# Five adjacency-quadrant sums moved into blocks three and four of the attention, half of the byte cast moved to GpSimd's transfers

**Profile.** One profiled execution on the slowest core, in us unless ns is written; L12 is line 12 of the kernel. 1 busy time (PEld: TensorE's weight loads), 2 busy tenths in 40 slices (PEclk: granted clock), 3 DMA queues, 4 the chain that ended last, 5 costly groups with the idle time before them and its releaser, 6 DMA issues.

```text
span 2368.5 us, 26710 instructions
## 1 busy us (share of the span) xinstructions
PE 2085.6 (88%) x9828; PEld 1032.3 (44%) x9828; DVE 1577.6 (67%) x1559; ACT 2009.8 (85%) x1100; POOL 78.1 (3%) x98
## 2 busy tenths in 40 slices
PE   6988887778777777689999999979989999999998
PEld 2333222222222222253333333334477888888886
DVE  6888776679778876776676767663356554544556
ACT  7999999999999999769999999944467767767777
POOL 0000000000000000000111111001100000000001
PEclk8999899999999999889999999989999999999999
DMA  7999654479997777818898988826657655565556
GB/s 249 355 343 332 268 196 183 183 262 341 327 336 271 288 289 292 293 76 323 328 351 331 353 327 312 320 71 231 248 185 242 204 165 146 143 200 144 146 173 191
DMA packets 208740, 593.18 MB, mean 250 GB/s; under 512 B 16752, under 2 KB 99056, under 8 KB 181648
## 3 DMA queue, kind: packets, MB, share of 16 engines
q1 hardware_dynamic: 195648, 544.35, 65.7%
q0 software_dynamic: 7296, 29.36, 3.4%
q10 hardware_dynamic: 5712, 18.35, 2.1%
HBM read 398.99 MB, written 193.00 MB: 250 GB/s over the span
## 4 chain that ended last, share of the span: by engine, by line
PE 39%; ACT 24%; issue 14%; DVE 12%; DMA 7%; SPq 3%; ACTq 0%; DVEq 0%; POOL 0%; POOLq 0%
PE psA L848 23%; ACT ring L918 12%; DVE ring L1167 8%; ACT ring L895 6%; ACT ring L927 5%; PE psA L684 5%; PE psB L804 5%; DMA early_in<-adj_scratch 3%; PE psB L690 2%; DMA adj_scratch<-mask 2%; DMA scores_scratch<-ring 1%; SPq L432 1%; PE psB L831 1%; SPq L439 1%; ACT adjr L1062 1%
## 5 line engine op out<-in xcount | busy, mean ns | idle before, releaser
L1167 DVE TENSOR_TENSOR ring<-ring,mask 128x2048 f32<-128x2048 f32 x384 | 862.4, 2287 | 287.2 <-ACT ring L927 150.0
L684 PE MATMUL psA<-ring,lhs 128*64 128x512 f32 x3072 | 722.0, 616 | 209.0 <-DVE ring L1167 189.9
L918 ACT ACTIVATE ring<-f_rows,f_half 128x2048 f32<-128x2048 f32 x382 | 743.2, 1989 | 29.1 <-PE psB L690 10.7
L848 PE MATMUL psA<-adjr,right 128*128 128x512 f32 x2688 | 622.2, 392 | 9.9 <-ACT adjr L1062 4.6
L1062 ACT ACTIVATE adjr<-adj 128x2048 fp32r<-128x2048 uint8 x252 | 465.3, 1910 | 167.3 <-PE psA L848 139.1
L848 PEld LDWEIGHTS psA<-adjr,right 128*128 128x128 f32 x2688 | 505.3, 189 | 118.0 <-ACT adjr L1062 4.6
L684 PEld LDWEIGHTS psA<-ring,lhs 128*64 128x64 f32 x3072 | 237.0, 141 | 673.3 <-issue 594.5
L895 ACT ACTIVATE ring<-ring 128x4096 f32<-128x4096 f32 x128 | 461.1, 3602 | 0.0
L690 PE MATMUL psB<-ring,ones 128*32 128x512 f32 x2048 | 246.2, 598 | 0.0
L684 PE MATMUL psB<-ring,lhs 128*64 128x512 f32 x1024 | 228.3, 598 | 12.7 <-DVE ring L1167 11.0
L927 ACT ACTIVATE ring<-ring 128x2048 f32<-128x2048 f32 x128 | 236.5, 1895 | 0.0
(11 more groups left out here) (133 smaller groups left out, 975.6 us busy)
## 6 DMA issues: line engine op xcount, KB each, us to landing
scores_scratch<-ring SPq DMA_DIRECT2D x64, 2048.0 KB, 8.1
ring<-scores_scratch SPq DMA_DIRECT2D x64, 2048.0 KB, 9.3
mask<-in_adjT SPq DMA_DIRECT2D x64, 1024.0 KB, 8.3
adj<-sums_scratch SPq DMA_DIRECT2D x240, 256.0 KB, 2.7
adj<-adj_scratch SPq DMA_DIRECT2D x96, 256.0 KB, 2.7
adj_scratch<-mask SPq DMA_DIRECT2D x64, 256.0 KB, 8.4
mask<-adj_scratch SPq DMA_DIRECT2D x64, 256.0 KB, 3.3
early_in<-adj_scratch SPq DMA_DIRECT2D x64, 256.0 KB, 4.3
```

The source lines that it names most:

```text
L684: mm = pe.matmul(acc[D * hh:D * hh + D, at], lhs[:, t, hh * D:(hh + 1) * D], ring[:, t, hh, at], start=first, stop=last, tile_position=(0, ...
L848: mm = pe.matmul(acc, w[:, g * STEPS + t, k], adjr[:, g, t], start=g + t + k == 0, stop=g == GROUPS - 1 and t == STEPS - 1 and k == 1)
L918: act.activation(ring[:, t, hh], f1, ACT.Tanh, bias=f2_half[:, ds(j * STEPS + t, 1), 2 * q + hh], scale=0.5).then_inc(tanh_done[t], 1)
L1167: dve.tensor_tensor(ring[:, t, hh], ring[:, t, hh], m, ALU.mult).then_inc(masked[t], 1)
```

**Old kernel.**

| | us |
|---|---|
| median of 3 runs (lowest, highest) | 2367.82 (2363.52, 2370.0) |
| the profiled execution, its span | 2370.22, 2368.5 |
| TensorE busy | 2085.6 (88%) |
| ScalarE busy | 2009.8 (85%) |
| VectorE busy | 1577.6 (67%) |
| casts to bytes on VectorE (L1293), 64 of 1221 ns each | 78.2 |
| mask multiplications on VectorE (L1167), 384 of 2287 ns each | 862.4 |
| tanh (L918), 382 of 1989 ns; exp of the first application (L895), 128 of 3602 ns | 743.2; 461.1 |
| bytes moved over the span | 593.18 MB, 250 GB/s |

**Computes.**

```python
Xw = einsum('hnd,hde->hne', Xh, W)                      # 4 heads of 64
f1 = einsum('hnd,hd->hn', Xw, V[:, 0, :, 0]); f2 = ...   # likewise with V[:, 1]
sig = sigmoid(f1[:, :, None] + f2[:, None, :])
att = masked_softmax(sig, adj != 0)                     # 4 x 4096 x 4096
Xa  = einsum('hij,hjd->hid', att, Xw)                   # first application
emb = mlp_block(batchnorm(Xa))
Y   = einsum('hij,hjd->hid', att, heads(emb))           # second application
x   = layernorm(x + mlp_block(elu(Y @ W.T)))
out = x @ weight[0]; p = x
for idx in range(1, 4):                                 # three hops
    p = adj @ p
    out = out + p @ weight[idx]
return layernorm(x + out)
```

**Modification.** VectorE's cast stays in block one alone. The second half of the adjacency is cast by 32 transfers from HBM to HBM that GpSimd issues, 28 of them in block two and four in block three, each released by a step's mask. Blocks two, three and four all load their masks as bytes. All five sums are made in blocks three and four, one unit in each turn of four steps (eight units in each block): the four quadrants are loaded at step 0, three sums made at step 1 and stored at step 2, and two with the bit flip made at step 3 and stored at the next step 0; the fifth sum shares the buffer of the first. What made sums in block four, in the product stage and in the first hop is gone, with the waits for it.

```diff
+def load_quarters(q):                     # SyncE
+    c, g = quarter_of(q)
+    if c == 0:
+        sp.wait_ge(converted[g // 2], 16 * 2 * STEPS)
+        sp.wait_ge(converted[2 + g // 2], 16 * 2 * STEPS)
+    for k in range(4):
+        sp.dma_start(quarter_in[:, k], bytes_of(k // 2, k % 2, c, g)).then_inc(quarters_read, 16)
+def store_sums(q, sums):
+    c, g = quarter_of(q)
+    for o in sums:
+        sp.wait_ge(quarters_summed, ITERS + SUMS * q + (1, 3, 2, 4, 5)[o])
+        sp.dma_start(sums_dram[o, c * GROUPS + g], sums8[o][:]).then_inc(sums_stored[o], 16)
+def sum_stage(b, j, t):
+    q = (b - PAIRS) * ITERS + j
+    if t == 0:
+        if q:
+            store_sums(q - 1, (3, 4))
+        load_quarters(q)
+    elif t == 2:
+        store_sums(q, (0, 2, 1))
...
                 sp.wait_ge(masked[t], 2 * it + 2)
-                if load:
-                    load_mask(at, ahead, t % 2)
+                if half < HALVES:
+                    if half and isinstance(then, int) and then % 2 == 0 and ahead == 0:
+                        sp.wait_ge(converted[then // 2], 16 * 2 * STEPS)
+                    load_mask(adj8_step(half, then, ahead), ahead, t % 2)
                 if t % 2:
                     spill(it, t)
+                if b >= PAIRS:
+                    sum_stage(b, j, t)
...
     def load_left(n, p, c):
...
-            if n == 0:
-                sp.wait_ge(sums_stored[LEFT[p]], sums_before(LEFT[p]) + 16 * SUM_UNITS)
...
     def load_xw(n, pair):
+        if r == 0:
+            for k in range(2):
+                sp.wait_ge(prod_stored[k], 16 * CHUNKS // 2)
...
-    for k in range(2):                    # ahead of the loads of the hops
-        sp.wait_ge(prod_stored[k], 16 * CHUNKS // 2)
...
+def sum_quarters(q, t):                   # VectorE
+    a11, a12, a21, a22 = [quarter_in[:, k].bitcast(I32) for k in range(4)]
+    to = [tile[:].bitcast(I32) for tile in sums8]        # sums8[4] is sums8[0]
+    if t == 1:
+        dve.wait_ge(quarters_read, 16 * ITERS + 16 * 4 * (q + 1))
+        ...
+        dve.tensor_tensor(to[0], a21, a22, ALU.add).then_inc(quarters_summed, 1)
+        dve.tensor_tensor(to[2], a11, a22, ALU.add).then_inc(quarters_summed, 1)
+        dve.tensor_tensor(to[1], a11, a12, ALU.add).then_inc(quarters_summed, 1)
+    elif t == 3:
+        dve.wait_ge(sums_stored[3], sums_before(3) + 16 * q)
+        dve.wait_ge(sums_stored[0], sums_before(0) + 16 * (q + 1))
+        dve.tensor_scalar(to[3], a22, ONE_OF_EACH, None, ALU.bitwise_xor)
+        dve.tensor_scalar(to[4], a11, ONE_OF_EACH, None, ALU.bitwise_xor).then_inc(flipped, 1)
+        dve.wait_ge(flipped, ITERS + q + 1)
+        dve.tensor_tensor(to[3], to[3], a12, ALU.add).then_inc(quarters_summed, 1)
+        dve.tensor_tensor(to[4], to[4], a21, ALU.add).then_inc(quarters_summed, 1)
...
-                sum_quarters(ch)          # product stage, and likewise in the first hop
...
+def convert(tile):                        # GpSimd
+    t = tile % STEPS
+    pool.dma_start(adj8_step(1, tile // STEPS, t), adjT[NT + tile].rearrange("p (h x) -> p h x", h=QUARTERS)
+                   ).then_inc(converted[tile // (2 * STEPS)], 16)
+tile = 0
+for b in (1, 2):
+    for j in range(ITERS):
+        for t in range(STEPS):
+            if tile < NT and (b == 1 and (j < ITERS // 2 or t < STEPS - 1) or b == 2 and t == 0):
+                pool.wait_ge(masked[t], 2 * (b * ITERS + j) + 2)
+                convert(tile)
+                tile += 1
```

More of the change, by code:

```diff
@@ L57 @@
 SUMS = 5
-EARLY = 3
 XW = 4
@@ L169, in gnn_kernel @@
     mixed = hop("mixed", [P, HALF_T, P])
-    quarter_in = placer(hop.at)("quarter_in", [P, 2, 4, STEPS * BANK], U8, 1)
     xw = hop("xw", [P, XW, CT, F])
@@ L174, in gnn_kernel @@
     adj8 = [hop(f"adj8_{g}", [P, STEPS * BANK], U8, 1) for g in (0, 1)]
-    sums8 = [hop(f"sums8_{o}", [P, STEPS * BANK], U8, 1) for o in (3, 4)]
     hop = placer(inv_at + 20 * 1024)
@@ L179, in gnn_kernel @@
     hopw = placer(inv_at + 12 * 1024)("hopw", [P, PAIRS, 4 * F])
-    early_sums = placer(mask_at)
-    early_in = early_sums("early_in", [P, 4, STEPS * BANK], U8, 1)
-    early8 = [early_sums(f"early8_{o}", [P, STEPS * BANK], U8, 1) for o in range(EARLY)]
+    spare = placer(mask_at)
+    quarter_in = spare("quarter_in", [P, 4, STEPS * BANK], U8, 1)
+    sums8 = [spare(f"sums8_{k}", [P, STEPS * BANK], U8, 1) for k in range(4)]
+    sums8.append(sums8[0])
     prd = placer(early_hop)
@@ L223, in gnn_kernel @@
         adj8_out = slots("adj8_out", STEPS)
+        converted = slots("converted", STEPS)
         tanh_done = slots("tanh_done", STEPS)
@@ L271, in gnn_kernel @@
         ln_small_done = sem("ln_small_done")
-        late_stored = slots("late_stored")
+        last_stored = sem("last_stored")
         cast_done = slots("cast_done", GROUPS)
@@ L292, in gnn_kernel, with quarter_of @@
         block = ctx.enter_context(nc.Block())
[L293 to L297, removed]
+        sums_stored = [*adj8_out, last_stored]
+        quarters_read, quarters_summed, flipped = adj_in[0], *adj8_ready[0:2]
         def sums_before(o):
-            return 16 * HALVES * ITERS + START if o < EARLY else 0
-        masks_read = 16 * 2 * ITERS
+            return 16 * ITERS + START if o < SUMS - 1 else 0
+        def quarter_of(q):
+            return q % QUARTERS, q // QUARTERS
+        masks_read = 16 * 3 * ITERS
         def unit(n, p, c):
             return (n * PRODUCTS + p) * QUARTERS + c
-        def summed_at(q):
-            return 1 + 2 * (q - CHUNKS)
         def bytes_of(rows, cols, c, g):
@@ L325, in gnn_kernel, with adj8_step, load_adj @@
         chunk_ps = [psA[:, s * 2 * BANK:(s + 1) * 2 * BANK] for s in range(2)]
+        def adj8_step(half, j, t):
+            span = QUARTERS * ITERS * P * STEPS
+            return adj8_dram[ds(half * span + j * (P * STEPS) + t + 1, span)].rearrange(
+                "(h p y) x -> p h y x", h=QUARTERS, y=STEPS)[0:P, :, 0]
         @block.sync
         def _(sp):
-            def load_adj(half, j, t, slot):
-                sp.dma_start(mask[:, slot], adjT[ds(half * NT + j * STEPS + t, 1)].rearrange("a p x -> p (a x)")
-                             ).then_inc(adj_in[t % STEPS], 16)
+            def load_adj(j, t, slot):
+                sp.dma_start(mask[:, slot], adjT[j * STEPS + t]).then_inc(adj_in[t], 16)
             sp.dma_start(v_sb[:], v12).then_inc(wv_in, 16)
@@ L367, in spill, with keep_bytes @@
                              ring[:, t].rearrange("p h i -> p (h i)")).then_inc(spilled[t], 16)
-            def read_adjacency(b, j, last):
-                half, it = b // PAIRS, b * ITERS + j
+            def keep_bytes(j):
+                last = j == ITERS - 1
                 for t in range(STEPS):
-                    sp.wait_ge(adj8_ready[t], half * ITERS + j + 1)
+                    sp.wait_ge(adj8_ready[t], j + 1)
                     if t < 2:
-                        load_adj(half, j, t + 2, t)
+                        load_adj(j, t + 2, t)
                     elif not last:
-                        sp.dma_start(mask[:, t - 2], adjT[ds(half * NT + j * STEPS + t + 2, 1)].rearrange(
-                            "a p x -> p (a x)")).then_inc(adj_in[t - 2], 16)
-                    sp.dma_start(adj8_step(half, j, t), mask8[:, t % 2].rearrange("p (h x) -> p h x", h=QUARTERS)
+                        load_adj(j + 1, t - 2, t - 2)
+                    sp.dma_start(adj8_step(0, j, t), mask8[:, t % 2].rearrange("p (h x) -> p h x", h=QUARTERS)
                                  ).then_inc(adj8_out[t], 16)
-                    if t % 2 == 0 and (t or not isinstance(j, int) or j):
-                        before = (it, t - 1) if t else (it - 1, STEPS - 1)
+                    if t % 2 == 0 and (t or j):
+                        before = (j, t - 1) if t else (j - 1, STEPS - 1)
                         sp.wait_ge(masked[before[1]], 2 * before[0] + 2)
@@ L387, in read_adjacency @@
                     if last and t > 1:
[L389 to L393, removed]
+                        sp.wait_ge(adj8_out[t - 2], 16 * ITERS + START)
+                        sp.wait_ge(adj8_out[t], 16 * ITERS + START)
+                        sp.wait_ge(masked[t], 2 * j + 2)
+                        load_mask(adj8_step(0, 0, t - 2), t - 2, t - 2)
+                    if t == 0 and j:
                         store_f1(j)
-                    if b == 0 and t == 3:
+                    if t == 3:
                         if j == 0:
@@ L400, in read_adjacency @@
                 if last:
-                    spill(it, STEPS - 1)
+                    spill(j, STEPS - 1)
+            def load_quarters(q):
[10 more added lines that the diff above has]
+                    sp.dma_start(sums_dram[o, c * GROUPS + g], sums8[o][:]).then_inc(sums_stored[o], 16)
@@ L403, in read_masks @@
+            def sum_stage(b, j, t):
[6 more added lines that the diff above has]
+                    store_sums(q, (0, 2, 1))
```

(136 more changed lines are left out.)

6 lines of the change are left out of this document (removed).

**Effect.** New time over old: 0.9884, so faster.

The changed kernel takes 2339.48 us (median of 4 runs, 2337.82 to 2342.91) where the kernel before takes 2367.36 us (2363.52 to 2370.0): 27.9 us less, a ratio of 0.9884 with a 95% interval of 0.9870 to 0.9898. The profiled execution has a span of 2336.0 us, 32.5 us less than that of before.

The account below looks back on a forecast made before the run. The prediction took ScalarE to pace the first application and TensorE the product stage. From 2368 us it took 10 for blocks three and four, added 4 for block two and took 8 for the first hop: 2354 us, range 2334 to 2376.

Parts of the forecast that it names:

- about 10 of the 17.7 us back: Blocks three and four: of ScalarE's 17.7 us of waits for late contractions and spills, about 10 us would be saved.
- the charge of 4 us for the conversion: Block two: casting transfers load the DMA engines more, so spills land later; 4 us added.
- The forecast's other side: Blocks two and three: slower casting transfers, late spills, masks and quadrants; ScalarE waits 1 us in 40 steps; about 2390 us.
- Both causes go: about 8 us: First hop: TensorE's waits of 4.6 us for a cast and 3.4 us for the right side vanish, about 8 us saved.
- so the sums that leave it give nothing more: Product stage: TensorE sets its pace, so removing VectorE's sums there saves nothing further.

**Why the prediction was right on the direction and on the cost of the conversion, and wrong on the size.**

The forecast was 2354 us, 14 us faster; the measured time is 2339.48 us, 27.9 us faster. The time lies in the range of 2334 to 2376 us, but the gain is twice the forecast. Two causes carry it. In the last of the four blocks of the first application VectorE no longer waits for quadrants of the adjacency to land in each pair of steps (-14.5 us). In the first hop, the first of the three products with the adjacency, neither a misplaced wait nor VectorE's sums hold TensorE any longer (-14.1 us).

Three steps of the forecast failed. The first hop was priced at the length of its waits, 8 us, and gave 14.1. The load of the f1 rows was put at nothing, unseen, and gave 4.0. And blocks three and four were priced by ScalarE's waits, 10 us, and gave 13.7: block four alone gave 14.5, and the conversion took back in block three what was saved there.

| term | forecast, us | measured, us |
|---|---|---|
| blocks three and four | -10 | -13.7 (+0.8 and -14.5) |
| conversion in block two | +4 | +3.0 |
| first hop | -8 | -14.1 |
| load of f1 in block one | not seen | -4.0 |

**Blocks three and four: "about 10 of the 17.7 us back" was right of ScalarE's waits, and they were the wrong measure of the gain.** The waits fell by 10.5 us, to 7.2, all of it in block four and just behind it; the 6.2 us at the start of block three, where no quadrant was loaded before, stayed (6.8). In block four VectorE waited 57.7 us for quadrants, and with that wait alone taken away in the kernel before (the sums read other data, all loads and stores were made as they were) the block and its tail fell from 262.6 to 248.0 us; the changed kernel has 248.1. The number of bytes and of sums therefore didn't pace it: VectorE's wait for the landing did, in a loop of mask, issue, landing and sums. ScalarE's waits understated the loss because VectorE had also fallen behind. From block four's first exp to its last, 8.6 us came back; from the last exp to the end of the reciprocals another 5.9 (28.5 us before, 22.6 after), in which ScalarE had no more scores of the first application to make. Putting the loads ahead of the stores in the old loop gained nothing measurable (2366.9 us against 2366.8), since the wait of 57.7 us for loads became one of 55.4 us for stores.

**Block three gave nothing back, because the conversion takes there what the missing float32 loads and casts gave.** The prediction charged the casting transfers to block two alone. With the four that fall in block three moved to block two, the quadrants landed in 4.4 us in place of 7.3, VectorE's waits for them at the start of the block fell from 16.5 to 2.1 us, block three fell from 241.5 to 236.3 us (240.8 in the kernel before), and block two did not grow.

**Block two: the charge of 4 us for the conversion was right; 3.0 us measured.** The DMA engines' share rose from 0.48 to 0.88 (350 to 420 us), the spills (scores stored for the second application) landed in 10.9 us in place of 7.6, and ScalarE, which had not waited in this block before, waited 2.5 us for them: the mechanism that the 4 us were charged for. The forecast's other side, casting transfers slower than plain ones and a kernel at 2390 us, did not happen: they landed in 8.8 us in block two, the plain float32 loads of the kernel before in 8.3. Of it the late quadrants of block three came true, and late spills no further than the 4 us had charged. The Trainium skill, in "DMA: Bandwidth & Descriptors", section "SWDGE vs HWDGE vs iDMA", says that a transfer that casts has to come from GpSimd. The trace has all 28 of that block in GpSimd's software queue; no run here tried another engine.

**First hop: "Both causes go: about 8 us" named both causes and missed what a wait costs behind it.** TensorE waited 4.6 us for a cast, whose load stood behind SyncE's wait for the stored products, and 3.4 us for the right side of its products, which VectorE made late behind its sums, but the hop became 14.1 us shorter. Of that, 8.0 us are TensorE's idle time (9.9 before, 1.9 after). In the other 6.1 us TensorE was busy and slow: 222.4 us busy for this hop before, 216.3 after, with the granted clock at 0.58 from 1723 to 1730 us, straight after a wait of 4.16 us, and at 0.81 from 1751 to 1760 us, after one of 3.38. By these two stretches the lower clock cost about 4.6 us (an estimate: 0.42 of 6.85 us and 0.19 of 9.0 us); the other 1.5 us stay open. With SyncE's wait for the stored products put back alone in the changed kernel, the hop lost 5.9 us, 4.0 of it the wait, and the 5 us behind it ran at 0.50. With that wait alone moved in the kernel before, the hop gained 8.3 us and the 3.5 us for a late right side stayed; the remaining 5.8 us are, by difference, those of the sums that left VectorE, which had stood 3.8 us for an earlier sum's store.

**Block one: 4.0 us that the prediction did not have at all.** The diff also moves ScalarE's load of the next block's f1 rows (the row terms of its scores) one step later. ScalarE works in order, and that load waited for the last f1 store; ScalarE stood 4.1 us there in the kernel before. With the line put back it stood 4.46 us and the kernel took 2344.68 us instead of 2339.48. The prediction had read ScalarE's waits from 480 us on only.

**Product stage (the products with the hop weights): "so the sums that leave it give nothing more" was right.** From the end of the first application to the end of the products both kernels need the same, 711.3 and 711.4 us.

**What to carry to other kernels.**

Small work that hangs on a transfer's round trip (issue, landing, store, buffer free) can pace a loop by that trip and not by its busy time. Here four steps for a unit in place of two removed it; a second buffer was not tried. Reordering alone only moved the wait from the loads to the stores, so look for the transfer that the loop will wait for next. An engine that is paced by another can also run late, and the lag is paid after the block's end, so measure to the point where the next stage starts and not by the pacing engine's waits alone. A short wait of TensorE costs more than its length when the granted clock falls behind it (here 5.9 us for a wait of 4.0), and any moved line in front of an in-order queue deserves its own look.

**What the runs showed of the hardware.**

Waits of 4.0 and 4.2 us of TensorE, which had run at a granted clock of 1.00, were each followed by some 5 to 7 us at 0.50 to 0.58, one of 3.4 us by 9 us at 0.81; after one of 0.4 us in the changed kernel the clock stayed at 1.00.

The trace counts a casting transfer by the bytes it writes: 7.27 MB for the 28 of block two, 256 KB each, although each reads 1 MB of float32. So in block two the DMA engines were busy for 0.91 of the time at only 221 GB/s, where block one shows 0.99 at 348. For such transfers the share tells the load and the GB/s do not.
